# Shift of the exponentials from a bound by LayerNorm; six of eight chunks of x prepared between products of the first band; row factors fetched by DMA; loads issued as slots empty

### What does this kernel compute?

```python
h = jnp.maximum(_layernorm(x, axis=-1), 0.0)      # eps 1e-5, no gain or offset
Wh = h @ W
s1 = Wh @ a[:128, 0];  s2 = Wh @ a[128:, 0]
e = leaky_relu(s1[:, None] + s2[None, :], 0.2)
attention = softmax(where(adj > 0, e, -9e15), axis=1)
return x + elu(attention @ Wh)
```

### Which lines change?

- The shift g is no longer the largest s2 but a bound known before any row is: a normalised row has a norm of at most sqrt(128), so s2 is at most sqrt(128) times the norm of the positive part of W a (`squares`, one product with ones, `bound`). The flag too comes from bounds. The maxima and the GpSimd reduction go.
- Only chunks 0 and 1, and the normalising of chunk 2, come ahead of the branch. The products of chunks 0 and 1 follow it; chunks 2 to 7 are prepared in band 0, whose chunks are written out one by one on all engines: chunk c holds the turning and products of chunk c + 2 and the statistics of chunk c + 3.
- Products leave PSUM on VectorE, multiplied by d there (`take_products`); d and beta come from PSUM by ScalarE (`source_factors`). GpSimd's multiplication by d goes.
- The reciprocal square root of chunks 3 to 7 is a bit-shift seed on VectorE and three Newton steps on GpSimd, in small linked operations (`late_variances`). Normalising: ScalarE, with scale and bias; GpSimd takes a half of chunks 0 and 1 and all of chunk 2.
- r of bands 0 and 1 is turned and exponentiated as before; those of all other bands are formed once (`turn_all_z`, `store_rows`), stored to DRAM, and fetched into all partitions by one DMA a band on SyncE.
- The mean row is cut into pieces by VectorE in chunk 7 of band 0. `add_mean` moves ahead of a band's last step.
- ScalarE issues its share of unit u + 4 when gate u is formed (`load_next`). SyncE stores a band behind its load of unit 15. `take_sums` follows unit 6; the reciprocals follow step 5, and elu stands in three parts behind steps 20, 23 and 25.

```diff
@@ SyncE, prologue and bands
-            for k in range(CHUNKS):
+            for k in range(EARLY):
                 for group in (0, 1):
                     load_x(sp, k, group)
-            for u in range(RAW_SLOTS):
+            for group in range(4):
+                load_x(sp, EARLY, group)
+            for u in range(2):
                 load_unit(sp, 0, u, (0, 1))
+            for u in range(2, RAW_SLOTS):
+                for group in range(4):
+                    load_x(sp, EARLY + u - 1, group)
+                load_unit(sp, 0, u, (0, 1))
...
+                        if u == UNITS - 4 and rows:
+
+                            sp.wait_ge(r_stored, 16)
+                            sp.wait_ge(weights_ready, band * BAND_STEPS + 1)
+                            sp.dma_start(rbc[:, 1 - half, :], r_runs[bass.ds(band + 1, 1), :].to_broadcast([P, BAND]))\
+                                .then_inc(r_in, 16)
+                        if u == UNITS - 1:
+                            sp.wait_ge(out_ready, band)
+                            store_band(sp, band - 1, range(4), out_done)
@@ GpSimd
+            def late_variances(n):
+                pool.wait_ge(stats_done, 2 * n + 2)
...
+                r = scale[:, part]
+                pool.wait_ge(seed_ready, n - EARLY)
+                for k in range(3):
+                    of = seed[:, :].bitcast(F32) if k == 0 else r
+                    link(nc.gpsimd.tensor_tensor(root[:, :], of, of, ALU.mult))
+                    link(nc.gpsimd.tensor_tensor(root[:, :], root[:, :], late_var[:, :], ALU.mult))
+                    link(nc.gpsimd.tensor_scalar(root[:, :], root[:, :], -0.5, 1.5, ALU.mult, ALU.add))
+                    link(nc.gpsimd.tensor_tensor(r, of, root[:, :], ALU.mult))
+                link(nc.gpsimd.tensor_tensor(root[:, :], late_total[:, :], r, ALU.mult))
+                link(nc.gpsimd.tensor_scalar(shift[:, part], root[:, :], -0.5, None, ALU.mult))
+                pool.sem_inc(norm_ready, 1)
@@ ScalarE, band 0 (its start: source_factors, relu, gates 0 and 1, in the order of the text)
+                    for u in range(2, UNITS):
+                        form_gates(0, u)
+                        n = u // 2 + 1
+                        if u % 2 == 1 and 5 <= u <= 13:
+                            normalise(n, 0)
+                            normalise(n, 1)
+                        if u == 4:
+                            exp_rows(1)
+                        if u % 2 == 0 and 6 <= u <= 14:
+                            relu(2 * (u // 2))
+                        if u % 2 == 1 and 5 <= u <= 15:
+                            relu(2 * (u // 2) + 1)
+                        if u % 2 == 0 and 6 <= u <= 14:
+                            source_factors(2 * (u // 2 - 1))
+                            source_factors(2 * (u // 2 - 1) + 1)
+                        load_next(0, u)
@@ VectorE, band 0
+                            weigh(0, 0, c * STEPS + s, s, c % 2)
...
+                            if s in (3, 6):
+                                ahead = 2 * c + 1 + s // 3
+                                dve.wait_ge(gate_ready, ahead + 1)
+                                turn_unit(ahead % GATE_SLOTS, 1 - c % 2, s // 3 - 1).then_inc(turned_ready, 1)
+                            n = c + EARLY + 1
+                            if n < CHUNKS and s < 2:
+                                statistics(n, s)
+                            if n < CHUNKS and s == 4:
+                                seeds(n)
+                            if EARLY <= c + 1 < CHUNKS and s in (5, 6):
+                                take_products(2 * (c + 1) + s - 5)
@@ TensorE, band 0
+                            if u == 3 and n < CHUNKS:
+                                turn(2 * n + 1)
+                            if u == 7 and n < CHUNKS:
+                                if c == 0:
+                                    pe.wait_ge(r_ready, 2)
+                                products(2 * n)
+                                products(2 * n + 1)
+                            if u == 7 and n + 1 < CHUNKS:
+                                turn(2 * n + 2)
...
+                            multiply(0, c, u, 0, c + u == 0, last)
```

More of the change, by code:

```diff
@@ L205, in safe_path @@
                     load_unit(sp, 0, u, (0, 1))
[L206 to L212, removed]
+                band_of_loads(1, 1)
+                with sp.Fori(1, BANDS // 2 - 1) as pair:
+                    for half in range(2):
+                        band_of_loads(pair * 2 + half, half)
+                band_of_loads(BANDS - 2, 0)
+                band_of_loads(BANDS - 1, 1, rows=False)
                 for h in range(2):
@@ new lines, in band_of_gates @@
+                def band_of_gates(band, half, last=False):
+                    for u in range(UNITS):
+                        form_gates(band, u)
+                        if isinstance(band, int) and band == 1:
+                            if u == 0:
+                                source_factors(GROUPS - 2)
+                                source_factors(GROUPS - 1)
+                            if u == 3:
+                                store_rows()
+                        if u + RAW_SLOTS < UNITS or not last:
+                            load_next(band, u)
+                        if u == 6:
@@ L446, in band_of_gates @@
                             take_sums(band - 1, 1 - half)
-                        if u == 13 and not last:
-                            exp_rows(band + 1, 1 - half)
-                exp_rows(0, 0)
-                band_of_gates(0, 0, first=True)
+                first_band()
                 band_of_gates(1, 1)
@@ L585, in _ @@
[L585 to L600 removed]
+            for part in range(2):
+                statistics(0, part)
@@ L649, in band_of_weights @@
+                def band_of_weights(band, half, last=False):
+                    if isinstance(band, int) and band == 1:
+                        dve.wait_ge(r_ready, 2)
+                    else:
+                        dve.wait_ge(r_in, (band - 1) * 16)
+                    for pair in range(2):
+                        steps(band, half, pair)
                     if last:
@@ L818, in multiply @@
                     ins.then_inc(weights_used, 1)
[L820 to L823 removed]
                 def add_mean(half):
[L827 removed]
+                    pe.wait_ge(mean_rows_ready, 1)
                     for b in range(3):
@@ L842, in band_of_products @@
-                    with pe.Fori(TURN_CHUNK, CHUNKS - 1) as chunk:
-                        chunk_of_products(band, chunk, half)
-                    add_mean(half)
-                    chunk_of_products(band, CHUNKS - 1, half, stop=True)
-                pe.wait_ge(w_first, 2)
-                for half in range(2):
-                    band_of_products(half, half, wait=False)
+                    chunk_of_products(band, CHUNKS - 1, half, stop=True)
+                products(0)
+                turn(2)
```

676 lines of the change are left out of this document (387 added, 289 removed).

### What does the profiler show before the change?

One profiled execution on the slowest core, in us unless ns is written; L12 is line 12 of the kernel. 1 busy time (PEld: TensorE's weight loads), 2 busy tenths in 40 slices (PEclk: granted clock), 3 DMA queues, 4 the chain that ended last, 5 costly groups with the idle time before them and its releaser, 6 DMA issues.

```text
span 1034.6 us, 21867 instructions
## 1 busy us (share of the span) xinstructions
PE 961.0 (93%) x8477; PEld 954.2 (92%) x8477; DVE 852.1 (82%) x825; ACT 523.6 (51%) x309; POOL 57.8 (6%) x63
## 2 busy tenths in 40 slices
PE   0658999999999999999998999999999999999996
PEld 0558999999999999999997999999999999999996
DVE  1859988888788889888885888888898888888895
ACT  0584545562565626562554616556265625656340
POOL 0629300000000000000000000000000000000000
PEclk9989999999999999999998999999999999999999
DMA  9639999997999989997999979999899989999840
GB/s 298 192 86 339 309 289 294 291 284 152 286 346 347 266 179 345 347 345 160 280 347 324 252 152 296 346 347 256 184 346 347 339 165 287 346 347 266 186 147 23
DMA packets 276009, 277.71 MB, mean 268 GB/s; under 512 B 9584, under 2 KB 271856, under 8 KB 275952
## 3 DMA queue, kind: packets, MB, share of 16 engines
q1 hardware_dynamic: 139312, 140.33, 49.5%
q10 hardware_dynamic: 136640, 136.59, 48.0%
HBM read 272.70 MB, written 4.19 MB: 268 GB/s over the span
## 4 chain that ended last, share of the span: by engine, by line
PE 79%; DVE 9%; DMA 3%; ACTq 3%; ACT 3%; issue 2%; SPq 1%; DVEq 0%; POOL 0%
PE ps L815 77%; DVE weights L607 4%; DMA raw<-in_adj 3%; ACT gate L414 2%; ACTq L176 2%; DVE stats L511 1%; SPq L183 1%; ACTq L167 1%; PE ps L802 1%; DVE weights L541 1%; DVE big L618 1%; DVE big L632 1%; DVE obuf L635 1%; PE ps L781 0%; PE ps L829 0%
## 5 line engine op out<-in xcount | busy, mean ns | idle before, releaser
L815 PE MATMUL ps<-wh,weights 128*128 (+1 forms) x8192 | 925.0, 276 | 25.7 <-DVE weights L607 20.7
L815 PEld LDWEIGHTS ps<-wh,weights 128*128 128x128 f32 x8192 | 921.8, 193 | 28.7 <-issue 27.5
L607 DVE SCALAR_TENSOR_TENSOR weights<-big,beta 128x1024 f32<-128x1024 f32 x512 | 651.6, 1292 | 107.2 <-PE ps L815 106.5
L414 ACT ACTIVATE gate<-raw 128x4096 uint8<-128x4096 int32 x127 | 459.2, 3617 | 437.0 <-DMA raw<-in_adj 247.2
L618 DVE STREAM_TRANSPOSE big<-gate 128x1024 int32<-128x1024 int32 x126 | 156.0, 1238 | 28.3 <-ACT gate L414 28.3
L774 PE MATMUL ps<-identf,weights 128*128 128x128 f32 x64 | 11.0, 299 | 29.9 <-POOL weights L267 25.9
L774 PEld LDWEIGHTS ps<-identf,weights 128*128 128x128 f32 x64 | 7.5, 152 | 32.0 <-issue 25.6
L438 ACT ACTIVATE big<-ps,rden 128x128 f32<-128x128 f32 x56 | 23.4, 417 | 0.0
L437 ACT ACTIVATE big<-ps,rden 128x128 f32<-128x128 f32 x56 | 22.9, 409 | 0.0
L308 POOL TENSOR_TENSOR wh<-wh,dcol x7 | 18.7, 2669 | 12.4 <-issue 12.2
L781 PE MATMUL ps<-wext,weights 128*128 128x130 f32 x128 | 17.9, 286 | 0.4 <-ACT weights L392 0.4
(11 more groups left out here) (65 smaller groups left out, 98.3 us busy)
## 6 DMA issues: line engine op xcount, KB each, us to landing
raw<-in_adj ACTq DMA_DIRECT2D x256, 512.0 KB, 14.4
raw<-in_adj SPq DMA_DIRECT2D x256, 512.0 KB, 13.5
out_x<-obuf SPq DMA_DIRECT2D x28, 128.0 KB, 2.0
xs<-in_x ACTq DMA_DIRECT2D x16, 128.0 KB, 5.7
xs<-in_x SPq DMA_DIRECT2D x16, 128.0 KB, 6.6
out_x<-obuf SPq DMA_DIRECT2D x4, 64.0 KB, 1.7
out_x<-obuf ACTq DMA_DIRECT2D x4, 64.0 KB, 1.9
wext<-in_L_gnn_W SPq DMA_DIRECT2D x1, 64.0 KB, 3.1
```

What stands on the lines that cost most here:

```text
L414: nc.scalar.activation(gate[:, u % GATE_SLOTS, :, :], raw[:, u % RAW_SLOTS, :, :], ACT.Sign)\
L607: nc.vector.scalar_tensor_tensor(weights[:, u % WT_SLOTS, :], rbc[:, half, :], beta[:, bass.ds(jt, 1)], turned_bytes[:, chunk, v // QUAD, ...
L815: ins = nc.tensor.matmul(acc[half][:, t // BANK_TILES, t % BANK_TILES, 0:FD], weights[:, u % WT_SLOTS, t * P:(t + 1) * P], moving, start=s ...
```

### How long did it take before?

| | |
|---|---|
| median of 3 runs | 1036.52 us (1036.16 to 1037.32) |
| the profiled execution | 1036.28 us |
| its span, first to last instruction | 1034.6 us |
| mean granted TensorE clock | 0.989 of full speed |
| PE matmul / DVE / ACT / POOL busy | 93% / 82% / 51% / 6% of the span |
| DMA | 277.71 MB, 268 GB/s on average |

### What was expected?

TensorE was taken to bound seven eighths of the run. Band 0's end at 196, bands 1 to 7 at 813.8 and epilogue 9.4 gave 1019.2, plus 1.7 around it: 1021 us, range 1001 to 1046.

### Faster or slower?

The edit saved 0.75% of the run time.

The changed kernel takes **1029.25 us** (median of 4 runs, 1028.57 to 1029.66) beside 1036.92 for the kernel before, measured again on the same chip: a ratio of 0.9925 [0.9908, 0.9942], 7.7 us or 0.75% faster. The forecast was 1021 us, 1.5% faster. The sign is right, the time is within the range, and half of the gain is missing. The profiled execution took 1028.57 us with a span of 1026.9.

What follows compares the result with a forecast made beforehand.

Steps and rivals of the forecast that it cites:

- chunk 0: Band 0's first chunk: ScalarE runs late, TensorE waits some 8 us and restarts at the lower clock (2.5 us).
- the jump back: Loop over pairs of bands, band from 548.1 us: TensorE's stall there stays, 8.1 us, with 48 steps instead of 64.
- first product: Start of the kernel: first L815 product at 38.6 us, 35.5 us sooner than now; bounds 35 to 43.
- D of chunk 1: Band 0: end of the turning after step 3 of chunk 1, forecast at 70.9 us.
- the normalising of chunk 3: ScalarE in band 0: starts at 61.8 us, after gates 0 to 5 and five pairs of issues at 1.3 us each.
- the ring: Band 0's loop over four engines: 20.4 us a chunk, 3.4 more than TensorE's work, with two waits of some 1.7 us.
- Bands 1 to 7: The bands after band 0: 829.5 us less 5.2 for turning z and 10.5 for waits, 813.8 us.
- the seven waits: One 1.5 us wait of L815 for weights in each of seven bands goes, since the store moves: 10.5 us.
- rival 3: Bands: row factors and stores bring back the loads' wait, 10.5 us stay, 1031 us (1036 with a late first product); chance 0.07.
- E of chunk 5: Band 0: end of the turning after step 6 of chunk 5, forecast at 160.5 us.
- GpSimd fitted, as charged: Band 0's late chunks: GpSimd's 14 chained operations just fit into 10 us, so nothing was charged.
- The end of band 0: Summed from VectorE's work and TensorE's lag of 1.9 us: band 0 ends at 196 us, against 195.7 now.

Runs made afterwards that it cites:

- e11: Changed kernel with ScalarE's issues of units 4 to 8 in band 0 put behind gates 2, 3 and 4: 1029.7 us, 0.9929.
- e6: Changed kernel with odd groups' products and the next turning moved in TensorE's queue from ahead of step 7 to ahead of the next chunk's step 2: 1004.6 us, 0.9689.
- e3: Kernel before with only SyncE's store of the band before moved behind its load of unit 15: 1025.78 us, 0.9889.
- e1: Changed kernel with chunk 1 of every band written out ahead of TensorE's chunk loop, making the loop body 64 steps again: 1037.41 us, 1.0006.
- e2: Kernel before with z turned ahead of chunk 1 instead of chunk 3, cutting the loop body from 64 to 48 steps: 1027.83 us, 0.9908.
- e10: Changed kernel with chunk 1 written out ahead of the loop in odd bands only, a loop body of 56 steps: 1037.03 us, 1.0.
- e5: Changed kernel with the loads of x for chunks 5, 6 and 7 moved behind units 5, 7 and 9 on SyncE: 1025.82 us, 0.989.
- e13: Changed kernel with ScalarE's two issues of unit 2 moved right behind those of unit 1: 1029.17 us, 0.9926.
- e12: Changed kernel with the edits of e5, e6 and e11 together: 1003.64 us, 0.968.

### Why the prediction missed half of the gain

Two steps failed on which the sum hangs, one in chunk 0 and one at the jump back. Their errors have opposite signs, so that the time within the range and the right sign are in part luck.

**Chunk 0** is where the gain went. From first product to D of chunk 1, 46.1 us passed where the forecast had 32.3, 13.8 more. The failed step is the start of the normalising of chunk 3, which was summed from ScalarE's own work with every pair of issues at 1.3 us and every gate started when ScalarE was free, as if its block had landed. The five pairs took 5.03, 9.06, 5.11, 2.15 and 2.11 us, and e11 shows that with the issues moved out of its way gate 4 waits 11.68 us for its block. So that normalising starts at 70.3 us instead of 61.8, although the first gate came 2.8 us early; the rest up to D, 2.8 us, is the slower normalising, the odd products at the lower clock and the restart behind them. The lateness reaches D through the queue order of the ring: in e6 normalising starts at 70.61, no sooner, and D falls 8.9 us earlier. The rate of single queues could have been looked for in a DMA view of the kernel before; only the mean of a stretch was used.

**Bands 1 to 7** were right in their mechanism and 9.7 us too long. Turning z and the seven waits went as worked out; e3 gives the store alone 10.9 us where 10.5 were counted. No wait came in their place: row factors and later issues stay hidden, so rival 3 is out. The failed step is "the jump back stays, 8.1 us": the body was placed by the nearer of two rows, 64 steps and 8, when the trace held no row between them that said where the stall begins. e1, e2 and e10 put it between 48 and 56 steps. This term alone makes 8.1 of the 9.7 us.

**The ring** was right: 21.0 us for 20.4, waits of 1.55 and 2.11 us for two of 1.7, and e6 shows that they come from the queue order named. Two sizes in it were off. A normalisation was taken at 0.25 us from the earlier trace rows, where instructions that read PSUM follow one another at that distance; here eight of them, reading SBUF, take 3.2 us for the 2.2 counted. (What makes them slower was not tested.) And one turn in which the clock fell to 0.93 took 22.7 us. From D of chunk 1 to E of chunk 5 that makes 93.5 us for 89.6. GpSimd fitted, as charged: its chain took 5.7 us of the 10 allowed, because its operations ran free between VectorE's weight steps more often than counted.

**The end of band 0** was summed from VectorE's work and a lag of TensorE, 35.5 us from E of chunk 5 on; it took 37.6, and from 181.8 us TensorE is busy 31.50 of 31.5 us, so its own queue sets the pace there.

In sum, against the forecast: first product -2.5, chunk 0 +13.8, D to E of chunk 5 +3.9, to the end of band 0 +2.1, bands -9.7, epilogue +0.1: 7.7 us, the difference of the spans. Had the jump back stayed as forecast, no gain would have been left: e1, the changed kernel with that stall, takes 1037.41 us, as long as the kernel before.

What is shown: the places of the waits, the queue order as the cause of the ring, the body's length as the cause of the stall, and that x's loads slow those of the gates in chunk 0 (e5). What share of chunk 0's 13.8 us is due to the pause in ScalarE's queue up to 22.9 us stays open: filling it (e13) only moved it. So does what bounds chunk 0 once the blocks come early, as in e12. The point between 48 and 56 steps was not narrowed.

### What carries over to other kernels?

Price work that is moved beside a loop by the circle of engines and slots that it is tied into, and look which queue entry frees the slot that another engine waits for: moving two entries by three steps brought 24.7 us here. Before every stage that starts on fresh loads, add up which queue carries which bytes by when; a mean rate over both queues hides that one of them stands empty, or that other loads land in between. Try the small edits of a large change alone first: two of them gave 20.6 us on the old kernel, the whole change 7.7.

### Seen on the hardware and not expected

- One queue of loads in packets of about 1 KB moved 211 to 216 GB/s, both together 341. With as many packets on both, 265 GB/s came in while the 2 KB packets of x landed on one of them, and 348 in the run where they came later.
- TensorE's wait at the jump back of a loop: none with a body of 48 steps (about 1550 matmuls and weight loads, in both kernels), 5.39 us with 56 (about 1800) and 5.03 to 5.50 us with 64, with some 2.5 us more at the lower clock. No length between was tried.
- GpSimd's 128 x 8 operations took 0.20 us alone and beside VectorE's turning, and 1.05 to 1.35 us when they met a weight step of about 1.25 us.
